# Slots of a Mamba pass rearranged: convolution, SiLU of z, LayerNorm, transposes, feed-forward products and folds

**Profile.** How to read it: one execution, slowest core, us unless ns; L and a number is a source line. 1 busy time by engine, 2 the same in 40 slices (tenths; PEclk the granted TensorE clock), 3 DMA queues, 4 the chain that set the end, 5 groups by cost and what they waited for, 6 DMA issues and landing times. The chain is left out here.

```text
span 3352.5 us, 40081 instructions
## 1 busy us (share of the span) xinstructions
PE 2793.5 (83%) x10946; PEld 1629.1 (49%) x10946; DVE 2347.6 (70%) x2829; ACT 2024.4 (60%) x3344; POOL 1744.5 (52%) x892
## 2 busy tenths in 40 slices
PE   5787887887887878877878875659999999999997
PEld 2232332333333333333323332327888888888886
DVE  1988988989889889888888889444444544444443
ACT  4666666676676676676676666345555555555542
POOL 0878988888888888889788888500000000000000
PEclk8788888878888879888888887769999999999999
DMA  4454545455464554645545454372322221222210
GB/s 138 90 170 126 140 150 145 129 159 130 137 173 105 158 148 120 173 129 135 164 131 139 144 146 125 108 254 93 95 68 88 71 92 63 88 75 88 69 57 14
DMA packets 236430, 404.11 MB, mean 121 GB/s; under 512 B 23120, under 2 KB 61776, under 8 KB 236240
## 3 DMA queue, kind: packets, MB, share of 16 engines
q1 hardware_dynamic: 173328, 292.95, 31.6%
q10 hardware_dynamic: 62912, 109.08, 10.1%
HBM read 278.21 MB, written 123.73 MB: 120 GB/s over the span
## 5 line engine op out<-in xcount | busy, mean ns | idle before, releaser
L964 DVE TENSOR_TENSOR_SCAN h<-bank,state,db 128x512 f32<-128x512 f32 x1024 | 1253.7, 1265 | 64.7 <-ACT bank L700 32.7
L839 POOL TENSOR_TENSOR hc<-h,c_rows 128x1024 f32<-128x1024 f32 x512 | 1199.6, 2370 | 188.6 <-PE bank L482 182.1
L700 ACT ACTIVATE bank<-d_bc,a_neg 128x512 f32<-128x512 f32 x1024 | 694.5, 686 | 427.6 <-DVE h L964 350.2
L1191 PE MATMUL s_bank<-s_end,weights_r 128*128 128x512 f32 x2048 | 472.4, 392 | 23.7 <-DVE s_end L1284 23.7
L948 DVE TENSOR_TENSOR db<-bank,du_bc 128x2048 f32<-128x2048 f32 x192 | 435.6, 2269 | 58.9 <-DMA du_bc<-du_rows 58.8
L1251 ACT ACTIVATE s_h<-s_bank,s_sc 128x512 f32<-128x512 f32 x256 | 176.0, 688 | 486.2 <-PE s_bank L1191 485.9
L1191 PE MATMUL s_bank<-s_mid,weights_r 128*128 128x512 f32 x2048 | 466.8, 389 | 0.0
L1191 PEld LDWEIGHTS s_bank<-s_end,weights_r 128*128 128x128 f32 x2048 | 385.8, 189 | 105.6 <-DVE s_end L1284 26.2
L1191 PEld LDWEIGHTS s_bank<-s_mid,weights_r 128*128 128x128 f32 x2048 | 384.4, 188 | 79.8
L547 PE MATMUL bank<-x_t,w 128*128 128x512 f32 x1088 | 385.1, 486 | 36.2 <-ACT ab L760 29.4
L461 PE MATMUL bank<-bc,w_spread 64*128 64x512 f32 x272 | 152.1, 572 | 279.5 <-DVE db L948 204.4
(11 more groups left out here) (111 smaller groups left out, 3109.5 us busy)
## 6 DMA issues: line engine op xcount, KB each, us to landing
ab<-ab ACTq DMA_DIRECT2D x272, 256.0 KB, 4.0
d_bc<-d_rows SPq DMA_DIRECT2D x256, 256.0 KB, 5.2
du_bc<-du_rows SPq DMA_DIRECT2D x256, 256.0 KB, 8.0
s_abr<-ab SPq DMA_DIRECT2D x128, 512.0 KB, 3.9
w<-w ACTq DMA_DIRECT2D x136, 256.0 KB, 3.7
d_rows<-sp_r SPq DMA_DIRECT2D x64, 256.0 KB, 2.0
du_rows<-sp_w SPq DMA_DIRECT2D x64, 256.0 KB, 2.4
xT_sb<-in_xT SPq DMA_DIRECT2D x16, 512.0 KB, 11.6
```

The costliest lines, as they stand in the source:

```text
L700: act.activation(decays[DECAY_BANK[g]][:], d_bc[c % 2][:, j, :], ACT.Exp, scale=a_neg[:, g:g + 1]).then_inc(decay, 1)
L839: pool.tensor_tensor(hc[:, k % HCSTEPS, at:at + HG], h[:, H_SLOT[k], at:at + HG], c_rows[:, q, :].unsqueeze(1).broadcast_to([P, HG, NT]), ...
L964: dve.tensor_tensor_scan(h[:, H_SLOT[k], j, :], decays[DECAY_BANK[g]][:], db[:, k % DBSTEPS, j, :], state[:, g:g + 1], ALU.mult, ALU.add). ...
L1191: last = pe.matmul(p_h[m % HBANKS][:], weights[:, at:at + P], ins[j][:, k, :], start=k == 0 and j == 0, stop=k == KH - 1 and j == parts - 1)
```

**Timings so far.**

- median of 3 runs: 3355.04 us
- the profiled execution's own time, and its span: 3354.35 us, 3352.5 us
- Mamba pass, about: the first 2150 us
- busy over the whole span: PE 2793.5 us (83%), DVE 2347.6 us (70%), ACT 2024.4 us (60%), POOL 1744.5 us (52%)
- busy in 330 to 455 us (125 us of the Mamba pass): PE 102.6 us, DVE 111.5 us, ACT 83.8 us, POOL 105.9 us; granted clock 0.85
- matmuls per span, TensorE: 10946
- DMA: 404.11 MB, mean 121 GB/s

**Computes.**

```python
# x: (4, 2048, 256) float32; d_inner 512, 16 states, 4 taps, 64 step-size columns, hidden width 1024
def mamba(x, ...):
    x, z = split(x @ in_proj_w.T)
    u = silu(causal_depthwise_conv(x, conv_w) + conv_b)
    dt_lo, B, C = split(u @ x_proj_w.T, [64, 16, 16])
    delta = softplus(dt_lo @ dt_proj_w.T + dt_proj_b)
    h[t] = exp(delta[t] * -exp(A_log)) * h[t-1] + delta[t] * u[t] * B[t]     # 512 x 16 states
    y = sum_n(h * C) + u * D_param
    return (y * silu(z)) @ out_proj_w.T

def ffn(x):
    h = silu(x @ w1.T * s1) * (x @ w2.T * s2)
    h = gelu(h @ h1.T * sh1)
    h = gelu(h @ h2.T * sh2)
    return h @ w3.T * s3

x1 = layernorm(x + mamba(x))
out = layernorm(x1 + ffn(x1))
```

**Patch.** The convolution's 16 products go into slots 0 to 10 and not 0 to 15; SiLU of u, x_proj and the first chunk's step sizes stand 5, 4 and 4 slots earlier. SiLU of z moves from slot 40 to 63, the LayerNorm's last step from 11 to 15, the transposes of x1 from 13 and 17 to 16 and 18. The 16 products with w1 and w2 start at slot 23 and end at 60. TensorE's fold stands first in its slot. The store of x1 is issued after the next tile's last chunk of copies, and x1 has one more tile's room for the first, empty store.

```diff
-CONV_SLOTS = range(0, KI * TAPS)
+CONV_SLOTS = [2 * i // 3 for i in range(KI * TAPS)]
-SILU_U_SLOT = 17
-XD_SLOTS = range(18, 18 + KI)
-DT_SLOTS = (24, 38, 54, 6)
+SILU_U_SLOT = 12
+XD_SLOTS = range(14, 14 + KI)
+DT_SLOTS = (20, 38, 54, 6)
...
-SILU_Z_SLOT = 40
+SILU_Z_SLOT = 63
+LN_SLOT = 15
...
-XT_PLACES = ((13, 2), (17, 1))
-AB_PLACES = ((25, 0), (30, 2), (32, 2), (34, 2), (35, 1), (36, 2), (38, 1), (40, 1), (41, 0), (44, 2), (46, 2),
-             (48, 2), (50, 2), (52, 2), (60, 2), (62, 2))
+XT_PLACES = ((16, 2), (18, 1))
+AB_PLACES = ((23, 0), (25, 0), (28, 2), (30, 2), (32, 2), (34, 2), (36, 2), (38, 1), (40, 1), (41, 0), (44, 2), (46, 2),
+             (48, 2), (50, 2), (52, 2), (60, 2))
@@ SyncE
+            def store_x1(t):
+                at = (x1[0:TILES].rearrange("(b q) s p c -> b q s p c", q=TILES_B)[t.b, t.tt] if exists(t)
+                      else x1[TILES])
+                sp.wait_ge(ln_out, t.count(SUB, SUB))
+                sp.sem_inc(waited, 1)
+                sp.dma_start(at.rearrange("s p c -> p s c"), res[:]).then_inc(x1_out, 16)
...
                 copies(t, 3)
+                store_x1(t)
                 sp.wait_ge(x1_out, t.count(16, 16))
...
                     copies(nxt, 2)
-                sp.wait_ge(ln_out, t.count(SUB, 2 * SUB))
-                sp.sem_inc(waited, 1)
-                sp.dma_start(x1[t.b, rows, :].rearrange("(s p) c -> p s c", p=P), res[:]).then_inc(x1_out, 16)
@@ TensorE
-                if i in CONV_SLOTS:
-                    conv_product(t, *divmod(i - CONV_SLOTS.start, TAPS))
+                for use, slot in enumerate(CONV_SLOTS):
+                    if i == slot:
+                        conv_product(t, *divmod(use, TAPS))
...
                 for i in range(NG):
                     n = OFF + i
+                    if n % JC == FOLD_AFTER % JC:
+                        now, g = at_group(t, n - FOLD_AFTER)
+                        if exists(now):
+                            fold_step(now, g // JC)
                     if n % JC == 1:
...
                             project(t, *part)
-                    if n % JC == FOLD_AFTER % JC:
-                        now, g = at_group(t, n - FOLD_AFTER)
-                        if exists(now):
-                            fold_step(now, g // JC)
                     if exists(t):
                         ffn(t, i)
@@ ScalarE
-                    if i == CONV_SLOTS.start + TAPS * j + TAPS:
+                    if i == CONV_SLOTS[TAPS * j + TAPS - 1] + 1:
...
-                elif i == 11:
+                elif i == LN_SLOT:
```

More of the change, by code:

```diff
@@ L365, in _ @@
                 tile(t)
-            sp.wait_ge(x1_out, 16 * TILES + 16)
+            store_x1(PAST)
+            sp.wait_ge(x1_out, PAST.count(16, 16))
         @block.tensor
@@ L397, in z_product @@
                         pe.wait_ge(xd_lo, t.count(1, 1))
-                        pe.wait_ge(ab_sb, ab_done(tile_before(t), 1))
+                        pe.wait_ge(ab_sb, ab_done(tile_before(t), 2))
                     else:
@@ L444, in step_sizes @@
                 else:
-                    pe.wait_ge(ab_sb, ab_done(tile_before(t), (6, 14, 16)[c - 1]))
+                    pe.wait_ge(ab_sb, ab_done(tile_before(t), (7, 15, 16)[c - 1]))
                 pe.matmul(p_dt[:], w_dt[:, c * P:(c + 1) * P], xd[:], start=True, stop=True).then_inc(dt_mm, 1)
@@ L452, in rows @@
                     pe.wait_ge(z_sb, t.count(KI, 3 + r))
-                    pe.wait_ge(ab_sb, ab_done(tile_before(t), 8 + r))
+                    pe.wait_ge(ab_sb, ab_done(tile_before(t), 9 + r))
                 else:
@@ L492, in project @@
                     elif not exists(nxt):
-                        pe.wait_ge(ab_sb, ab_done(t, 9))
+                        pe.wait_ge(ab_sb, ab_done(t, 10))
                     elif s == 0 and exists(nxt.following()):
@@ L540, in ffn_product @@
                         pe.wait_ge(xd_lo, nxt.count(1, 1))
[L541 to L544, removed]
+                    elif e in (7, 9):
+                        pe.wait_ge(z_sb, nxt.count(KI, 3 if e == 7 else 4))
+                    elif e in (2, 10, 15):
+                        pe.wait_ge(sp_dve, nxt.count(2 * KI, 2 + 2 * (2, 10, 15).index(e)))
                 for k in range(KM):
@@ L939, in _ @@
             dve.sem_inc(y_sb, 1)
-            dve.sem_inc(x1_out, 16)
             def times_b(t, k):
@@ L1727, in program @@
                     a["w1T"], a["w2T"], *rows, w12, x1, ab)
-        x1_rows, out_rows = (v.rearrange("b l c -> (b l) c") for v in (x1, out))
+        x1_rows = x1[1:TILES + 1].rearrange("t s p c -> (t s p) c")
+        out_rows = out.rearrange("b l c -> (b l) c")
         scales = [a["s1"], a["s2"], a["sh1"], a["sh2"]]
@@ L1788 @@
            for k, x in arrays.items()}
-    x1 = nc.dram_tensor("x1", (BATCH, SEQ, DM), F32, kind="Internal").ap()
+    x1 = nc.dram_tensor("x1", (TILES + 1, SUB, P, DM), F32, kind="Internal").ap()
     w12 = nc.dram_tensor("w12", (KH, P, 2, KM, P), F32, kind="Internal").ap()
```

**Forecast.** VectorE's fixed slot order was taken to bound the Mamba pass; 3.8 + 3.0 + 1.2 - 2.5 = 5.5 us per tile, 88 us over 16 tiles, gave 3355 - 88 = 3267 us. Predicted 3270 us, range 3220 to 3335.

**After the run.** Change in run time: -4.2%.

The changed kernel takes 3219.42 us (median of 4 runs, 3208.49 to 3221.13) beside 3356.94 us for the kernel before (4 runs). The ratio is 0.9581, 95% interval 0.9553 to 0.9608: about 137 us less. The profiled execution took 3219.4 us, its span is 3217.5 us.

What follows compares the result with a forecast made beforehand.

Steps and rivals of the forecast that it cites:

- What bounds the kernel: Mamba pass, two thirds of the span: VectorE in fixed slot order, busy about 88%; only its waits can shrink.
- Softplus's wait: VectorE's wait for softplus's last ScalarE step, 4.4 us per tile; SiLU of z at slot 63 was to gain 3.8.
- The wait of the skip (u x D added to the folded sum) for the fold: VectorE's wait for TensorE's fold, 4.0 us per tile, behind an x_proj product; fold first was to gain 3 us.
- The wait for du_bc (delta x u, brought by DMA): VectorE's wait, 2.9 us per tile, half at chunk 0; step sizes four slots earlier were to gain 1.2 us.
- The give-back of 2.5 us per tile: Fuller ScalarE slots 12 to 23: scans' waits for decays and TensorE's for the LayerNorm were to cost 2.5 us.

**Why the prediction was wrong in size and right in direction.**

The prediction was 3270 us with a range of 3220 to 3335; the kernel took 3219.42 us, 0.6 us under the range, a gain of 137 us where 85 were forecast. The main cause of the outcome: in the Mamba pass VectorE idled 249 us between its first and last scan (2058.3 - 1809.0), and 119 us after (1928.5 - 1809.3), because ScalarE's long pieces (SiLU of z and SiLU of u with their table loads, some 4.5 us each, and the LayerNorm's last step, 5.2 us of waiting for GpSimd and 2.1 us of work) no longer stand in front of something that is due. SiLU of z left the softplus steps, SiLU of u now runs while VectorE computes db, and the LayerNorm comes when GpSimd is done. Step by step:

- **What bounds the kernel** was right. VectorE's busy time is the same to 0.3 us, and the scan stretch's 129.8 us are idle time taken away.
- **Softplus's wait** was to give 3.8 us per tile by moving SiLU of z away from the softplus steps. It fell from 67.5 to 12.4 us, 3.4 us per tile. SiLU of z moved alone measured 3315.8 us beside 3361.8, a gain of 46 us; this wait lost 62 us there, and 25.6 us came back as waits of scans for decays. That nothing comes back at the new place, as the prediction had it, holds only because the change also moved the last w2 product away from there (with it still in place, 21 to 22 us of waits).
- **The wait of the skip (u x D added to the folded sum) for the fold** was to give 3.0 us per tile by putting the fold first. It fell from 61.5 to 7.8 us, 3.4 us per tile. But the reason was half right: fold first alone also ended this wait (8.0 us left) and gained only 33 us, and with the fold put back last the changed kernel kept the wait away (4.0 us) and took 3228.5 us. SiLU of u five slots earlier, and the LayerNorm and transposes behind it, remove what the fold waited behind. That the size of this term fits is thus in part luck: fold first alone ended the wait and made the other waits longer, for a gain of 33 us; the rest came with moves that the prediction booked as a loss.
- **The wait for du_bc (delta x u, brought by DMA)** was to give 1.2 us per tile, for earlier step sizes of chunk 0. Chunk 0's wait did go, from 24.8 us to nothing, somewhat more than forecast, though the fold put first alone had already brought it to 5.6 us. But the sum went from 42.1 to 44.5 us: chunk 3, whose step sizes were not moved, waited 1.4 us before and 30.2 us after. The likely reason is that slots 14 to 24 now pass without their waits: in each kernel in which such waits stand, chunk 3 waits only 1.0 to 2.3 us.
- **The give-back of 2.5 us per tile** is the step that failed, and with 40 us of the sum the largest error in it. The prediction counted that ScalarE's slots 12 to 23 "get fuller" and that scans would wait more for decays. They waited 27.9 us and not 32.7, and in slots 12 to 23, where the loss was to be, 1.5 us and not 28.3. The loss is real where the rearrangement is left out or half made: with only fold and SiLU of z moved, waits for decays rose to 113 us (3288 us); with also the LayerNorm late but the front as before, 120 us (3302 us); with the dense front (convolution, SiLU of u, x_proj and the first step sizes earlier) but the LayerNorm early, 157 us (3308 us). Only both moves together, with the new places of the w1 and w2 products, brought them to 28 us and the time to 3219 us. The prediction judged slots by how full they are and not by what VectorE does beside each long piece, and it missed ScalarE's wait of 5.2 us per tile for GpSimd at the LayerNorm, which at slot 15 is gone.
- **Not counted:** the wait for the low rows (what rounding left over of the rows of B and C; 13.3 to 0.3 us, since x_proj is early) and scans' waits for GpSimd's product (29.9 to 21.9 us), together 21 us.

The sum over the stretch, in us: softplus 55.1, skip 53.7, du_bc -2.4, decays 4.8, low rows 13.0, GpSimd's product 8.0, less 2.3 of small waits that the profile puts down to issue or to GpSimd's db: 129.9, the 129.8 us measured. A higher clock of TensorE is not the reason: it was 0.86 in this stretch beside 0.84, but 0.87 in the kernel with only fold and SiLU of z moved, which was 69 us slower.

The Trainium skill, PSUM — Partial Sum Buffer, section Engine vs sequencer instructions, says that the queues of ScalarE, VectorE and GpSimd are strictly first in, first out and that matmuls start in program order; the traces agree: in the kernel before, a LayerNorm step that waited 5.2 us for GpSimd held back the decay behind it until VectorE's scan had waited 1.77 us for it.

What is still open: how much of the 83 us that the dense front with the w1 and w2 products' new places is worth (3302 to 3219 us) comes from the products; the trace puts 22 us of VectorE's waits to the one that moved from slot 62 to 60, and no run moved it alone. The store of x1 was not moved alone either. That SiLU of u is hidden because it lies beside a db product is read from the traces; SiLU was not tried in the slots next to its new one. Open too are the 7 us of the changed kernel that the fold's place may be worth (ratio 0.9581 beside 0.9601), which the intervals don't separate. That GpSimd is held less by folds is what the trace shows beside it, not a proof.

**What to carry to other kernels.**

In a statically ordered program look first for the long pieces of the feeding engine, and for its own waits, and put them where the bounding engine has work that needs nothing from it (here SiLU of u, 4.6 us, beside a db product of 2.27 us); how busy a range of slots is on average says little. Before counting a wait of the bounding engine as gain, look at what its other feeders do at that moment: where a second engine is late at the same place, taking away one wait renames it. Changes of this sort should be tried in combination too, since two groups of moves that gained nothing alone (+13 and +20 us) gained 69 us together.

**What the runs showed of the hardware.**

A switch of ScalarE's tables costs here what the load takes and nothing beside it. In the changed kernel the load at 982.37 began 0.02 us after the decay before it ended (981.67 + 0.68), and the SiLU behind it began at 983.66, 1.29 us after the load's start; the whole of SiLU of u, two loads and two activations, took 4.61 us (982.37 to 986.98). The Trainium skill, ScalarE: Activation LUTs, section What ACT_TABLE_LOAD costs, gives 1283 ns for the load, with which the trace agrees, and some 1380 ns of drain on top, about 2.66 us for a switch; the trace shows no such drain, and the measurement decides.

With the old front, the old w1 and w2 places and SiLU of z at slot 63, ScalarE stood 8.1 and 7.2 us at the two turns of the loop over sequences, with nothing that the profile names to wait for; the last instructions ahead were a copy and the DMA issue of its store. In the changed kernel, where that product is two slots earlier and SiLU of z is last, it didn't stand at either turn.

GpSimd's chain of seven operations on 128x4 elements takes 2.4 us once it starts, but in the kernel before it started only at 1044.07, 2.8 us after ScalarE had nothing else to do (1040.60 + 0.69), as two products of 4.68 us together stood before it on GpSimd. GpSimd's timeline of the kernel before:

```profile
1039.30 4.68 POOL L839 TENSOR_TENSOR hc<-h,c_rows 128x1024 f32<-128x1024 f32 x2
1044.07 0.19 POOL L879 TENSOR_SCALAR var<-mv 128x4 f32<-128x4 f32 x1
...
1046.26 0.19 POOL L890 TENSOR_SCALAR nb<-nb 128x4 f32<-128x4 f32 x1 [0.20 <-POOL nb L888]
```
